# Three turn banks in a split-precision attention kernel: score chunks and transposes in pairs, row maximum ahead of two low parts

### What does this kernel compute?

```python
def xattn(queries, keys, values, mask, Wq, bq, Wk, bk, Wv, bv, ln_gamma, ln_beta):
    Q = queries @ Wq + bq
    K = keys @ Wk + bk
    V = values @ Wv + bv
    scores = jnp.einsum('bik,bjk->bij', Q, K) / SCALE
    scores = jnp.where(mask == 0, -jnp.inf, scores)
    probs = jax.nn.softmax(scores, axis=-1)
    context = jnp.einsum('bij,bjk->bik', probs, V)
    return layernorm(context) * ln_gamma + ln_beta

x = x + xattn(layernorm(x), ctx, ctx, mask, ...)
x = x + ffn(layernorm(x), wg, w1, b1, w2, b2)   # top-1 of 8 experts, 1024 slots each
```

### What was edited?

- The turn banks are three, and `small` is gone: the value product, the places and the logits take their turns in the same banks, and so do the biases of the setup. A group's bank is the one of the group three before it.
- TensorE's queue in a step: score chunk 0, the transposes of the attention output, score chunk 1, probability transposes 0 and 1, score chunks 2 and 3, probability transposes 2 and 3, the value product (before: between blocks 3 and 4 of `attend`), both `xn` transposes (before: around the first two blocks of `attend`), then `attend`.
- VectorE makes the row maximum of tile t before the low parts of probability groups 2 and 3 of tile t-1, and waits for those transposes to have been made ahead of it. `xn2` comes ahead of the value bias. Both low parts of the next batch's transposed context are made in step r = 2 (before: one in r = 1).
- ScalarE prepares the mask around the first two probability groups (before: after groups 1 and 2). Token normalization and the key-bias sums go two tiles in their old place and two a step later, between the probability groups; the high part of the transposed context goes half in r = 1 and half in r = 2.

The diff, cut to its core:

```diff
         out.append(("attn", t - 2, 0))
     if tile_ok(t - 1):
         out += [("probs", t - 1, c) for c in range(NC)]
+    if tile_ok(t - 2):
+        out.append(("value", t - 2, 0))
     if batch_ok(b):
         if r == 1:
             out += [("xn", b, 0), ("xn", b, 1)]
         if r == 2:
             out += [("qk", b, 0), ("qk", b, 1)]
+    if batch_ok(b - 2) and r == 3:
+        out.append(("places", b - 2, 0))
     if tile_ok(t - 3):
-        out.append(("xn2", t - 3, 0))
...
-SPLIT_KINDS = ("product", "probs", "attn", "xn", "qk")
+BANKS = 3
+SETUP_TURNS = [("setup", 0, 0), ("setup", 0, 1), ("product", 0, 0), ("biases", 0, 0)]
+READ_BY_DVE = ("product", "biases", "probs", "attn", "xn", "qk", "value", "places")
+NOT_BY_ACT = ("biases", "value", "places")
-SPLITS = {g: n for n, g in enumerate(g for g in TURNS if g[0] in SPLIT_KINDS)}
+SPLITS = {g: n for n, g in enumerate(g for g in TURNS if g[0] in READ_BY_DVE)}
+EVACS = {g: n for n, g in enumerate(g for g in TURNS if g[0] not in NOT_BY_ACT)}
...
-        turn = [ctx.enter_context(nc.psum_tensor(f"turn{n}", [P, CH], F32)) for n in range(2)]
+        turn = [ctx.enter_context(nc.psum_tensor(f"turn{n}", [P, CH], F32)) for n in range(BANKS)]
-        small = ctx.enter_context(nc.psum_tensor("small", [P, CH], F32))
...
-            def tokens_norm(at):
-
-                act.wait_ge(S["shift_set"], at.count(lambda t: t // QT + 2))
-                for i in range(QT):
-                    xi = xb[(at.batch + 1) % 2][:, i, :]
+            def norm_tokens(at, tiles):
+
+                of = at.batch + 1
+                act.wait_ge(S["shift_set"], of + 1)
+                for i in tiles:
+                    xi = xb[of % 2][:, i, :]
                     last = a.activation(xi, xi, ACT.Identity, bias=shiftx[:, i:i + 1], scale=rstdx[:, i:i + 1])
-                last.then_inc(S["xnorm_done"], 1)
+                if i == QT - 1:
+                    last.then_inc(S["xnorm_done"], 1)
+
+            def kb_sums(of, tiles):
+
+                act.wait_ge(S["kb_prod_set"], of + 1)
+                for i in tiles:
+                    xi = xb[of % 2][:, i, :]
+                    a.activation(xi, xi, ACT.Copy, accum_out=kb_sum[:, i:i + 1]).then_inc(S["kb_sum_set"], 1)
 
             def probs_high(at, c):
                 t = at.t
                 g = ("probs", t - 1, c)
-                bank = turn[TURN_NO[g] % 2]
...
-                    evac(at, g, t, 1, attnT_hi[:].rearrange("p k q -> p (k q)"), turn[TURN_NO[g] % 2][:, 0:KT * P])
+                    evac(at, g, t, 1, attnT_hi[:].rearrange("p k q -> p (k q)"), turn[TURN_NO[g] % BANKS][:, 0:KT * P])
                 for c in range(NC):
+                    if tile_ok(t) and c in (0, 2):
+                        mask_prep(at, c // 2)
                     if tile_ok(t - 1):
                         probs_high(at, c)
-                    if tile_ok(t) and c in (1, 2):
-                        mask_prep(at, c - 1)
+                    if batch_ok(b + 1) and r == 1 and b >= 0 and c in (0, 1):
+                        norm_tokens(at, (2 + c,))
+                    if batch_ok(b) and r == 0 and c in (0, 1):
+                        kb_sums(b, (2 + c,))
                 if t == NT:
...
-                        evac(at, g, t, QT, xnT_hi[:, k, :], turn[TURN_NO[g] % 2][:])
+                        evac(at, g, t, QT, xnT_hi[:, k, :], turn[TURN_NO[g] % BANKS][:])
                 if batch_ok(b + 1) and r == 2:
+                    ctxT_high(at, (b + 1) % 2, 0, SKP // 2, SKP)
                     ctxT_high(at, (b + 1) % 2, 1)
...
                 if batch_ok(b + 1) and r == 0 and t > FIRST_STEP:
-                    tokens_norm(at)
+                    norm_tokens(at, (0, 1))
                 if batch_ok(b + 1) and r == 1:
-                    ctxT_high(at, (b + 1) % 2, 0)
+                    ctxT_high(at, (b + 1) % 2, 0, 0, SKP // 2)
                 if batch_ok(b + 1) and r == 3:
-                    act.wait_ge(S["kb_prod_set"], at.count(lambda t: t // QT + 2))
-                    for i in range(QT):
-                        xi = xb[(b + 1) % 2][:, i, :]
-                        a.activation(xi, xi, ACT.Copy, accum_out=kb_sum[:, i:i + 1]).then_inc(S["kb_sum_set"], 1)
+                    kb_sums(b + 1, (0, 1))
                 if tile_ok(t - 1):
                     act.wait_ge(S["sum_inv"], at.count(lambda t: t))
...
-                if tile_ok(t - 1):
-                    probs_low(at, 2)
...
-                if tile_ok(t - 1):
-                    probs_low(at, 3)
...
+                    if tile_ok(t - 1):
+                        dve.wait_ge(S["turn_full"], at.count(nth(TURN_NO, ("probs", t - 1, NC - 1), t)))
                     v.tensor_tensor_reduce(out=probs[:].rearrange("p (c w) -> p c w", c=NC), in0=scores[:, :, 0:CW],
                                            in1=mask_neg[:].rearrange("p (c w) -> p c w", c=NC), scale=SCALE,
...
-                if stats:
-                    token_moments(at)
-                if tile_ok(t - 2):
-                    dve.wait_ge(S["small_full"], at.count(nth(SMALL_NO, ("value", t - 2), t)))
-                    TT(out=value[:], in0=small[:, D:2 * D], in1=bv_all[:], op=ALU.add).then_inc(S["small_read"], 1)
-                if batch_ok(b + 1) and r == 1:
-                    for k in range(KT):
-                        g = ("xn", b + 1, k)
-                        low(at, g, t, QT, xnT_lo[:, k, :], turn[TURN_NO[g] % 2][:], xnT_hi[:, k, :])
+                if tile_ok(t - 1):
+                    probs_low(at, 2)
+                    probs_low(at, 3)
...
-                    dve.wait_ge(S["small_read"], at.count(nth(SMALL_READ, ("value", t - 2), t)))
+                    g = ("value", t - 2, 0)
+                    dve.wait_ge(S["turn_full"], at.count(nth(TURN_NO, g, t)))
+                    TT(out=value[:], in0=turn[TURN_NO[g] % BANKS][:, 0:D], in1=bv_all[:], op=ALU.add) \
+                        .then_inc(S["turn_low"], 1)
+                if stats:
+                    token_moments(at)
+                if batch_ok(b + 1) and r == 1:
+                    for k in range(KT):
+                        g = ("xn", b + 1, k)
+                        low(at, g, t, QT, xnT_lo[:, k, :], turn[TURN_NO[g] % BANKS][:], xnT_hi[:, k, :])
+                if tile_ok(t - 2):
+                    dve.wait_ge(S["turn_low"], at.count(nth(SPLITS, ("value", t - 2, 0), t)))
                     v.bn_stats(bn1[:], value[:]).then_inc(S["bn1_set"], 1)
                 if stats:
...
-                if batch_ok(b + 1) and r == 1:
+                if batch_ok(b + 1) and r == 2:
                     ctxT_low(at, (b + 1) % 2, 0)
-                if batch_ok(b + 1) and r == 2:
+                    qk_low(at, 0)
                     ctxT_low(at, (b + 1) % 2, 1)
-                    qk_low(at, 0)
                     qk_low(at, 1)
...
             def turn_bank(at, group, t0, per):
                 n = TURN_NO[group]
-                before = TURNS[n - 2]
+                before = TURNS[n - BANKS]
...
+                if before[0] in READ_BY_DVE:
+                    pe.wait_ge(S["turn_low"], at.count(shifted(SPLITS)))
...
+            def value_product(at):
+
+                t = at.t
+                if t == 2:
+                    pe.wait_ge(S["weights_in"], 32)
+                    pe.wait_ge(S["wv_lo_set"], 1)
+                pe.wait_ge(S["turn_low"], at.count(nth(SPLITS, ("attn", t - 2, 0), t)))
+                bank = turn_bank(at, ("value", t - 2, 0), t, 1)
+                for k in range(KT):
+                    last = three(bank[:, 0:D], attnT_hi[:, k, :], attnT_lo[:, k, :],
+                                 wv_hi[:, k, :], wv_lo[:, k, :], k == 0, k == KT - 1)
+                last.then_inc(S["turn_full"], 1)
+
...
 
             def step(at):
                 t, b, r = at.t, at.batch, at.quarter
-                for c in range(NC):
+                if tile_ok(t):
+                    score_chunk(at, 0)
+                if tile_ok(t - 2):
+                    attn_turn(at)
+                for c in (0, 2):
                     if tile_ok(t):
-                        score_chunk(at, c)
-                    if c == 0 and tile_ok(t - 2):
-                        attn_turn(at)
+                        if c == 2:
+                            score_chunk(at, 2)
+                        score_chunk(at, c + 1)
                     if tile_ok(t - 1):
                         probs_turn(at, c)
+                        probs_turn(at, c + 1)
+                if tile_ok(t - 2):
+                    value_product(at)
                 if batch_ok(b + 1) and r == 1:
                     xn_turn(at, 0)
-                if tile_ok(t - 1):
-                    attend(at, 0, 2)
-                if batch_ok(b + 1) and r == 1:
                     xn_turn(at, 1)
                 if tile_ok(t - 1):
-                    attend(at, 2, 4)
-                if tile_ok(t - 2):
-                    if t == 2:
```

(89 more changed lines are left out.)

24 lines of the change are left out of this document (12 added, 12 removed).

### What does the profiler show before the change?

The page is one execution under the profiler, slowest core; times in us unless marked ns, Lnnn a source line. Parts: engine busy times, 40 slices in busy tenths (PEclk is TensorE's granted clock), DMA queues, the critical chain, the costliest instruction groups (busy, mean ns, idle before and its releaser), DMA issues.

```text
span 1324.6 us, 23693 instructions
## 1 busy us (share of the span) xinstructions
PE 1245.1 (94%) x8625; PEld 1156.1 (87%) x8625; DVE 982.6 (74%) x2360; ACT 755.8 (57%) x1415; POOL 564.8 (43%) x548
## 2 busy tenths in 40 slices
PE   5999999999999999999999999995699999999997
PEld 4899899899998989989899898994599999999996
DVE  4677787877878778787787877865577777677774
ACT  5676766767667676676766767653143333334331
POOL 3333344443454434544345443433253364255342
PEclk9999999999999999999999999997799999999999
DMA  7776634536345353443534435340312331232200
GB/s 247 247 241 198 208 132 155 178 119 203 134 158 174 123 200 129 165 169 128 197 124 170 161 132 178 105 143 20 144 66 72 115 107 54 90 114 78 74 29 13
DMA packets 96964, 181.93 MB, mean 137 GB/s; under 512 B 8880, under 2 KB 76822, under 8 KB 96720
## 3 DMA queue, kind: packets, MB, share of 16 engines
q1 hardware_dynamic: 90704, 166.31, 37.2%
q0 software_dynamic: 6144, 14.09, 2.8%
HBM read 149.38 MB, written 33.82 MB: 138 GB/s over the span
## 4 chain that ended last, share of the span: by engine, by line
PE 59%; DVE 26%; ACT 8%; issue 4%; POOL 2%; DMA 1%; SPq 0%; POOLq 0%; DVEq 0%; ACTq 0%
DVE probs L767 6%; PE turn L981 5%; PE hps L1340 4%; PE hps L1341 4%; PE acc L1340 4%; PE hps L1342 4%; PE acc L1341 4%; PE acc L1342 4%; PE scores L927 4%; PE scores L929 4%; PE scores L928 4%; ACT probsT_hi L516 3%; DVE over L857 3%; PE outp L929 3%; PE outp L927 3%
## 5 line engine op out<-in xcount | busy, mean ns | idle before, releaser
L927 PE MATMUL outp<-ctx_hi,probsT_hi 128*128 128x256 f32 (+1 forms) x832 | 245.1, 295 | 0.0
L929 PE MATMUL outp<-ctx_hi,probsT_lo 128*128 128x256 f32 (+1 forms) x832 | 233.6, 281 | 0.0
L928 PE MATMUL outp<-ctx_lo,probsT_hi 128*128 128x256 f32 (+1 forms) x832 | 233.1, 280 | 0.0
L1254 ACT ACTIVATE hid_hi<-hid 128x512 fp32r<-128x512 f32 x128 | 81.0, 633 | 237.9 <-DVE hid L1302 237.9
L927 PE MATMUL scores<-ctxT_hi,qkT_hi 128*128 128x402 f32 x512 | 199.4, 389 | 4.6 <-DVE qkT_lo L655 2.5
L653 DVE TENSOR_TENSOR probsT_lo<-turn,probsT_hi 128x512 fp32r<-128x512 f32 (+1 forms) x256 | 149.9, 586 | 57.7 <-ACT probsT_hi L516 55.5
L928 PE MATMUL scores<-ctxT_lo,qkT_hi 128*128 128x402 f32 x512 | 178.1, 348 | 0.0
L929 PE MATMUL scores<-ctxT_hi,qkT_lo 128*128 128x402 f32 x512 | 178.0, 348 | 0.0
L516 ACT ACTIVATE probsT_hi<-turn 128x512 fp32r<-128x512 f32 (+1 forms) x256 | 131.3, 513 | 75.1 <-PE turn L981 66.1
L456 POOL TENSOR_TENSOR row<-ve,halves 128x1 f32<-128x1 f32 x64 | 35.9, 561 | 292.3 <-DVE ve L753 292.2
L1302 DVE TENSOR_SCALAR hid<-hps,room 128x512 f32<-128x512 f32 x128 | 95.7, 748 | 87.1 <-PE hps L1342 86.8
(11 more groups left out here) (160 smaller groups left out, 3235.3 us busy)
## 6 DMA issues: line engine op xcount, KB each, us to landing
mask_in<-in_mask_BxSxS_ik SPq DMA_DIRECT2D x64, 800.5 KB, 4.5
ctxT_lo_raw<-in_ctx_1024T SPq DMA_DIRECT2D x32, 804.0 KB, 7.4
room<-in_L_ffn_w SPq DMA_DIRECT2D x16, 1024.0 KB, 5.6
ctx_lo_raw<-in_ctx SPq DMA_DIRECT2D x16, 640.0 KB, 7.5
slots<-blank SPq DMA_DIRECT2D x8, 1040.0 KB, 9.4
rows<-slots SPq DMA_DIRECT2D x16, 520.0 KB, 3.4
room<-in_x SPq DMA_DIRECT2D x16, 512.0 KB, 9.2
ctx_lo_raw<-in_ctx SPq DMA_DIRECT2D x16, 512.0 KB
```

The lines of the kernel that those rows point to most:

```text
L927: mm(out, w_hi, m_hi, start=first, stop=False)
L928: mm(out, w_hi, m_lo, start=False, stop=False)
L929: return mm(out, w_lo, m_hi, start=False, stop=last)
```

### What were the times without the change?

| | us |
|---|---|
| median of three runs (lowest, highest) | 1329.32 (1329.22, 1332.1) |
| the profiled execution, its own time | 1326.39 |
| the profiled execution, its span | 1324.6 |
| PE busy | 1245.1 (94%) |
| DVE busy | 982.6 (74%) |
| ACT busy | 755.8 (57%) |
| mean granted TensorE clock | 0.983 |

### What was expected?

TensorE was taken to bound the attention stage. Losses of 30 + 9 us less wins of 18 + 5 us gave +16 us, taken as +12 us: 1341 us, 8 times in 10 between 1323 and 1354 us.

### What happened to the run time?

Change in run time: +6.2%.

| | before | after |
|---|---|---|
| median, us (lowest, highest) | 1329.27 (1325.99, 1332.1) | 1411.71 (1404.13, 1415.38) |
| ratio to before, 95% interval | | 1.062 (1.058 to 1.066) |
| span of the profiled execution, us | 1324.6 | 1413.6 |
| PE busy, us | 1245.1 | 1280.4 |
| last attention matmul starts, us | 906.9 | 992.1 |

The kernel is 82 us slower. The expert stage is not touched: of the 89 us between the spans 85 us lie before the last attention matmul.

The account below looks back on a forecast made before the run.

Parts of the forecast that it names:

- a wait for one bank: Attention stage: the first token transpose needs the third probability group's bank, whose low part now stands behind the row maximum.
- the standing was priced at its own length: TensorE at the token transposes: stands 2.0 us in one tile of each batch, 15 times, a loss of 30 us.
- The wait itself: Token transposes: row maximum to following work 2.0 us plus low part 0.69 us, against 0.7 us of value product; 30 us.
- The same bank in the next step: Next tile: the first score-side product needs that bank after 18 matmuls, waiting 0.6 us, 15 times; a loss of 9 us.
- 18 us from two waits: TensorE's waits for the normalized tile, 9.8 us, and the attention output, 8.2 us, should nearly go; a win of 18 us.
- 5 us from fewer steps between transposes and matmuls: Score chunks and transposes in pairs remove one such step per tile, 0.08 us each; a win of 5 us over 64 tiles.
- further short waits vanish: Attention stage: short waits go when TensorE falls behind its helpers, so the sum of +16 us was taken as +12 us.

### Why was the prediction wrong?

The forecast was 1341 us, 12 us slower, by a wait for one bank; the measured time is 1411.7 us, 82 us slower. The direction and the bank that TensorE waits for were right, the size was not.

- **Main cause.** With three banks, the token transposes of each batch use the bank of the third group of probability transposes. The change put that group's low part behind the row maximum on VectorE and put the transposes right behind the value product on TensorE. TensorE stands some 2.6 us a batch there, 40.0 us in all, and in 11 of the 15 batches it then runs at half clock for some 7 us. With the transposes alone moved behind block 8 of the attention product the kernel took 1351.4 us: this one wait and its clock cost 60 of the 82 us.
- **The step that failed: the standing was priced at its own length.** The forecast counted 2.0 us of standing for 15 batches as 30 us and put the clock behind it at nothing. TensorE's granted clock went to 0.50 in these places, and attention matmuls that follow each other every 0.12 us at full clock followed each other every 0.22 us. The half clock cost 39.8 us in the attention stage, 3.1 us before. Filling the standing with 252 matmuls whose result is thrown away brought 1381.0 us, 31 us faster, with 4.0 us lost to the clock: the clock falls because TensorE stands, though not behind each stand. In the profiled runs the change costs 89 us where the forecast had 12. Of the 77 us between, 37 are the clock; the other 40 are standing, 52 us more than before, and the next points say where. The Trainium skill, "TensorE: Matmul & The Clock Gate", section "What's actually happening", says that the array's clock is gated by how busy it has been of late and has two states, 2.4 and 1.2 GHz; the granted 1.00 and 0.50 here agree. By the same page of the Trainium skill, section "HAM oscillation — how this bites in real kernels", the cost is the throttled time times one half. With the 92.3 us that the windows show at half clock that is an estimate of 46 us; with busy time alone it is 39.8 us.
- **The wait itself was 40.0 us and not 30.** The forecast let VectorE begin the row maximum as soon as the last transposes were done. In one batch they started at 524.06 us and took 0.71 us, and the row maximum began at 525.85 us: VectorE had first to finish the low part of the second probability group (0.68 us, from 524.29 us), a statistic, its aggregate, an add and a copy. That low part was late because a residual add ahead of it took 1.51 us, where most take 0.48 us. The forecast's rows were read in the step after this one, where the add takes 0.48 us; in the step of the token transposes it took 1.64 us before the change too.
- **The same bank in the next step**, forecast at 0.6 us for the first of the two products (`qk`) that multiply the transposed tokens there, 9 us in all: 13.6 us, 0.9 us each, in the run that put the value product behind the first four attention blocks, where the two waits can be told apart. Right in kind, too small.
- **The wins, forecast at 18 us from two waits and 5 us from fewer steps between transposes and matmuls.** The wait for the normalized tile (9.8 us) went. The wait for the attention output did not; it grew from 8.2 to 11.6 us. The two token normalizations taken away from ScalarE there were outweighed: the two that stay wait for the token shift, which VectorE now makes after the row maximum and both low parts. ScalarE's wait for it was 3.1 us before (200 to 860 us) and 18.2 us after (200 to 900 us). The 5 us did not show in the runs with few waits: from the first score matmul to the last of the attention product, TensorE's busy time less what the half clock took was 846.6 us before and 840.6 us in the change, but 845.0 us with the token transposes alone moved and 846.3 us in the kernel of 1344.4 us below.
- **That further short waits vanish** held for few of them: 3.2 us ahead of the probability transposes went. On the whole the short waits grew. Waits for the bank of a `qk` product went from 2.2 us (the normalized tile's transposes, for the first product's bank) to 6.3 us (the attention output's transposes, for the second's), and two new ones came, the value product's for the bank of the second probability group (18.9 - 13.6 = some 5 us) and one at block 8 of the attention product (4.4 us).
- **What the low parts' place alone is worth.** With the low parts of the third and fourth group in front of the row maximum again, the kernel took 1391.7 us, only 20 us less. The token transposes waited 5.5 us, but the bank of the second `qk` product was now freed late (30.0 us of standing), behind two low parts of the next batch's context that the change had put into one step. With these split over two steps again it took 1344.4 us, 15 us above before. The change thus holds two bank waits. Which of them binds depends on the remedy: with the token transposes moved instead, the second stayed at 6.2 us.
- **What stays open.** At 1344.4 us the three banks, the pairs and ScalarE's halves are left, 15 us slower than before: 11 us more of standing and 5 us more by the clock. With ScalarE's work back as before too it took 1372.5 us, so the halves and the earlier mask together save 28 us, and the loss comes from the banks, the pairs, the places of the value product and the token transposes, or VectorE's normalized tile ahead of the value bias. These were not tried one by one.

### What carries over to other kernels?

Where buffers go round in a fixed order, write down for every user which earlier group holds its buffer and what stands ahead of that group's last reader in its engine's queue. One rare user (here once a batch) is enough to set the cost, and an operation moved "out of the way" of the critical engine may be the one that frees the buffer. Price a stand of TensorE not by its length alone: look whether the granted clock falls in it. Work that doesn't need the bank, moved into the stand, can be worth more than the stand: here it took away 40.0 us of waiting and saved 60 us. Take one such wait away, and look again for the next bank in the round before judging the idea: one remedy here left that wait at 6.2 us, the other made it 30.0 us.

### What did the runs show of the hardware?

- A stand of TensorE of some 2.6 us brought a granted clock of 0.50 for some 7 us, of which half is lost, in 11 of 15 batches, for half as long in two, and not at all in two. In the run with the low parts in front of the row maximum, stands of 2.15 us brought it for half as long in 6 of 14 batches, and it also came in five places where TensorE stood for no more than 1.3 us at a time. Needless matmuls in the stand kept the clock at 1.00 and made the kernel 31 us faster.
- A VectorE subtraction of 128x1608 from two SBUF operands takes 1.83 us as a rule, and took 3.38 us in a place where GpSimd runs a product of 128x1024 from SBUF beside it. Timeline of the kernel after:

```profile
548.72 1.83 DVE L700 TENSOR_TENSOR ctxT_lo<-ctxT_lo_raw,ctxT_hi 128x1608 fp32r<-128x1608 f32 x1
...
549.18 3.63 POOL L468 TENSOR_TENSOR room<-room,kbias 128x1024 f32<-128x1024 f32 x1
...
551.12 3.38 DVE L700 TENSOR_TENSOR ctxT_lo<-ctxT_lo_raw,ctxT_hi 128x1608 fp32r<-128x1608 f32 x1
```

The GpSimd product overlaps both subtractions, and the second is the one that is stretched. The first had begun 0.46 us before the product; the second began while the product ran, and ended 1.69 us after it. Before the change the median of these subtractions was 1.83 us over all batches, after it 1.92 us, and 2.60 us between 300 and 560 us. The residual add of 1.51 us also began, at 522.86 us, while GpSimd ran a subtraction (521.66 to 524.08 us), and ended 0.29 us after it. The Trainium skill, "GPSIMD Engine Reference", section "Specifications", says that GpSimd shares its SBUF interfaces with VectorE and contends with VectorE's instructions that have two SBUF inputs, as this one has. The trace agrees for the second operation; the first, which by the profile ran beside the same product for 1.37 of its 1.83 us, was not stretched. No run took the product away.
